# Four column tiles of 32 instead of two of 64 in every fp32 product of a recurrent kernel

## The edit

The helper's tile width is halved, so each fp32 product is four matmuls of 32 output features each instead of two of 64. Only the constant changes; the bf16 products and the one matmul that writes 32 partitions stay as they are.

```diff
-TILE = 64
+TILE = 32
```

## What the kernel has to compute

```python
def _tower(x, w_in, b_in, blocks):
    h = _leaky(x @ w_in + b_in)
    for w1, b1, w2, b2 in blocks:
        h = _leaky(_leaky(h @ w1 + b1) @ w2 + b2 + h)
    return h

def step(prev_delta, xk):
    fk, k = xk
    d = jnp.where(k == 0, fk[:, DELTA_IDX], jax.lax.stop_gradient(prev_delta))
    fk = fk.at[:, DELTA_IDX].set(d)
    fe = _tower(fk[:, :N_FLAT], fw_in, fb_in, flat_blocks)
    pe = _tower(fk[:, N_FLAT:], pw_in, pb_in, path_blocks)
    h = _leaky(jnp.concatenate([fe, pe], axis=-1) @ cw1 + cb1)
    delta = jax.nn.sigmoid(h @ cw2 + cb2)[:, 0]
    return (delta, delta)
```

## The kernel as it stood

| | before |
|---|---|
| time, median of 3 runs | 585.42 us (585.18 to 588.43) |
| span of the profiled execution, slowest core | 583.8 us |
| spans of the eight cores | 581.0 to 583.8 us |
| granted TensorE clock, both dies | 0.999 to 1.000 |
| TensorE matmuls | 564.2 us busy, 10561 instructions |
| TensorE weight loads | 427.4 us busy, 10561 instructions |
| VectorE | 421.1 us busy, 1683 instructions |
| ScalarE | 353.9 us busy, 1679 instructions |

### Its profile

One profiled execution on the slowest core, in us unless ns is written; L12 is line 12 of the kernel. 1 busy time (PEld: TensorE's weight loads), 2 busy tenths in 40 slices (PEclk: granted clock), 3 DMA queues, 4 the chain that ended last, 5 costly groups with the idle time before them and its releaser, 6 DMA issues.

```text
span 583.8 us, 26262 instructions; the slowest of 8 cores (581.0 to 583.8 us)
## 1 busy us (share of the span) xinstructions
PE 564.2 (97%) x10561; PEld 427.4 (73%) x10561; DVE 421.1 (72%) x1683; ACT 353.9 (61%) x1679; POOL 6.7 (1%) x5
## 2 busy tenths in 40 slices
PE   7999999999999999999999999999999999999997
PEld 3777777777777777777777777777777777777775
DVE  5777777777777777777777777777777777777762
ACT  2566666666666666666666666666666666666665
POOL 4000000000000000000000000000000000000000
PEclk9999999999999999999999999999999999999999
DMA  5000000000000000000000000000000000000000
GB/s 123 3 3 3 3 3 3 4 2 3 3 3 3 3 2 3 3 3 4 3 3 3 3 4 3 3 3 2 4 2 4 2 3 3 3 4 3 3 3 2
DMA packets 1548, 3.51 MB, mean 6 GB/s; under 512 B 578, under 2 KB 1122, under 8 KB 1412
## 3 DMA queue, kind: packets, MB, share of 16 engines
q1 hardware_dynamic: 948, 1.74, 1.4%
q10 hardware_dynamic: 480, 0.09, 0.1%
HBM read 1.80 MB, written 0.03 MB: 3 GB/s over the span
## 4 chain that ended last, share of the span: by engine, by line
PE 90%; ACT 5%; issue 2%; DMA 2%; DVE 0%; SPq 0%; ACTq 0%; DVEq 0%
PE ps_path L513 22%; PE ps_1a_2b L513 19%; PE ps_head L513 12%; PE ps_2a L513 12%; PE ps_out L513 10%; PE ps_1a_2b L552 8%; PE ps_1b L513 7%; ACT relu_1a L251 5%; DMA hidden_w<-hidden 2%; SPq L224 0%; ACT relu_2b L251 0%; ACT sigma L340 0%; DVE p_sum L384 0%; DVE made_columns L404 0%; ACT relu_1b L251 0%
## 5 line engine op out<-in xcount | busy, mean ns | idle before, releaser
L513 PE MATMUL ps_path<-x_all,in_w 128*64 128x128 f32 (+1 forms) x1000 | 85.2, 249 | 0.0
L426 DVE SCALAR_TENSOR_TENSOR res<-ps_1b,relu_1b 128x64 f32<-128x64 f32 x128 | 28.7, 224 | 58.6 <-ACT relu_1b L251 58.6
L251 ACT ACTIVATE relu_head<-ps_head 128x64 f32<-128x64 f32 x128 | 28.7, 224 | 55.7 <-PE ps_head L513 55.7
L251 ACT ACTIVATE relu_2a<-ps_2a 128x64 f32<-128x64 f32 x128 | 28.7, 224 | 55.2 <-PE ps_2a L513 55.2
L552 PE MATMUL ps_1a_2b<-warm 128*128 128x128 bf16 x254 | 61.7, 243 | 0.0
L251 ACT ACTIVATE relu_1a<-ps_1a_2b 128x64 f32<-128x64 f32 x128 | 28.7, 224 | 53.9 <-PE ps_1a_2b L513 53.9
L430 DVE SCALAR_TENSOR_TENSOR res<-ps_1a_2b,relu_2b 128x64 f32<-128x64 f32 x128 | 28.7, 225 | 45.0 <-ACT relu_2b L251 44.7
L513 PE MATMUL ps_1b<-relu_1a,hidden_w 128*64 128x64 f32 x512 | 42.9, 246 | 11.3
L513 PEld LDWEIGHTS ps_path<-x_all,in_w 128*64 128x64 f32 x1000 | 51.0, 138 | 0.6 <-issue 0.6
L417 DVE TENSOR_TENSOR most_in<-sigma,minus_ring 128x64 f32<-128x64 f32 x128 | 28.8, 225 | 30.9 <-ACT sigma L340 30.8
L513 PE MATMUL ps_path<-p_mid,hidden_w 128*64 128x128 f32 x512 | 50.3, 274 | 0.6 <-DVE x_ring L359 0.3
(11 more groups left out here) (137 smaller groups left out, 1452.4 us busy)
## 6 DMA issues: line engine op xcount, KB each, us to landing
x_all<-x SPq DMA_DIRECT2D x1, 390.0 KB
hidden_w<-hidden SPq DMA_DIRECT2D x2, 192.0 KB, 7.6
hidden_w<-hidden SPq DMA_DIRECT2D x1, 320.0 KB, 10.0
hidden_w<-hidden SPq DMA_DIRECT2D x2, 128.0 KB, 6.3
hidden_w<-hidden SPq DMA_DIRECT2D x1, 256.0 KB, 4.2
x_all<-x SPq DMA_DIRECT2D x1, 64.0 KB, 2.1
out<-delta SPq DMA_DIRECT2D x3, 8.0 KB
in_w<-inputs ACTq DMA_DIRECT2D x1, 32.0 KB, 2.3
```

Source lines behind the costliest of these rows:

```text
L251: return act.activation(dst, src, ACT.Relu, bias=0.0, scale=POS)
L426: dve.scalar_tensor_tensor(res1[:, :], z_1b, NEG, relu_1b[:, :], ALU.mult, ALU.add).then_inc(s_res1, 1)
L513: last = pe.matmul(dst[at:at + TILE, :], w[:, at:at + TILE], src, start=start, stop=True, skip_group_check=not start)
```

## Timing with the edit

The edit cost 11.2% of the run time.

| | before | after |
|---|---|---|
| time, median of 4 runs each | 585.98 us (585.18 to 588.43) | 653.52 us (647.4 to 655.25) |
| ratio to before | | 1.112 (95% interval 1.106 to 1.118) |
| spans of the eight cores, profiled execution | 581.0 to 583.8 us | 638.9 to 653.5 us |
| granted TensorE clock | 0.999 to 1.000 | 0.995 to 1.000 |
| TensorE loads and matmuls | 21122 | 41690 |

What follows compares the result with a forecast made beforehand. It took a chain of small dependent products, 90% of it on TensorE, as the bound. 27 ns less and 10 to 20 ns more on 762 products gave 5 to 13 us, partly swallowed: 576 us, 552 to 605 in 8 of 10 cases.

Steps and rivals of the forecast that it cites:

- The tiles stream side by side, so queued products keep their spacing.: Products following one another on TensorE: four tiles stream side by side as two do, with no longer spacing than 0.12 us.
- Each product that starts after a wait becomes 7 to 17 ns shorter: Six path products a step: net gain on 6 x 127 = 762 products, 5 to 13 us, some of it swallowed.
- 27 ns less by the halved first weight load: Products starting after a wait: a 32-column load ahead of the first pass takes about 27 ns from each.
- The strongest way to the other side: Issue of sixteen instructions a product: spacing 160 ns, 38 us more, 623 us; slower by over 1% had chance 0.28.
- 762 products: Products that start after a wait on the path, taken as six a step: 6 x 127.
- The doubled number of instructions costs 10 to 20 ns a product.: Twice as many loads and matmuls: two more tiles put a product's last one 10 to 20 ns later.

## Afterwards

### Why the prediction was wrong

The forecast was 576 us, from 552 to 605, and faster rather than slower. Measured was 653.52 us against 585.98. **The main cause: TensorE runs out of instructions.** Four tiles need 329 TensorE instructions a step in place of 169. They come in blocks of 256, and the changed kernel would use up a block in 3.41 us, while a block follows another every 3.7 to 3.8 us. At the borders of blocks TensorE stands still, 101 to 118 times by core for up to 1.2 us, and steps lose 57 to 70 us by it, while an undisturbed step is as short as before (4.39 us; 4.41 us before). The run that shows it took instructions away and left width, chain and clock as they were: with the path products (those of the tower that doesn't depend on the step before) cut to one of their four tiles the changed kernel had 269 instructions a step and took 592.66 us, beside 587.91 us for the kernel before on that chip. The run that shows it from the other side kept all instructions and gave each step 0.70 us more, by copies on ScalarE ahead of the sigmoid: with that delay two tiles took 677.05 us and four tiles 676.89 us.

- *The tiles stream side by side, so queued products keep their spacing.* Right: products of 64 columns start 0.11 us apart on four tiles (0.12 on two), products of 128 columns 0.22 us apart on both.
- *Each product that starts after a wait becomes 7 to 17 ns shorter: 27 ns less by the halved first weight load, 10 to 20 ns more by two more tiles.* Right up to the start of the last matmul, wrong from there on. The first pass did get 27 ns shorter (its matmul records last 243 ns in place of 270, and the second pass begins 80 ns after the first in place of 107), and the last of the matmuls starts 100 ns after the first in place of 113. The traces of the kernel before didn't give these 27 ns, though: they have a 32-column tile whose matmul starts 0.03 us after its load, and 64-column tiles whose matmul starts at once with the load, so that the size was a guess that came out right. But from the last matmul's start to ScalarE's it is now 286 ns in place of 269. From the first load to the activation, such a product takes 388 ns, where it took 384. The gain stood in the modelled end of the last record (0.32 us after the load in place of 0.34), which no reader of the result sees. How the 17 ns arise wasn't tried. The undisturbed step became 0.02 us shorter all the same. Behind two of these products stand a bf16 filler and the next product of the chain, and there it pays that the last matmul starts earlier: from the first matmul of the one product to the first of the other it is 411 and 438 ns, where it was 427 and 454. The step's 0.02 us are 2.5 us in all, where 5 to 13 us were forecast.
- *The strongest way to the other side: sixteen instructions for a product can't be issued in the 110 ns that eight take.* This was the right worry with the wrong mechanism. Within a block they are issued in that time. The limit is that of fetching, 256 instructions in about 3.7 us, and it shows over a whole step. The forecast gave this side 623 us, by 50 ns for each of 762 products; the loss is instead some 110 stalls of about half a microsecond.
- *The doubled number of instructions costs 10 to 20 ns a product.* This is the step that failed. The sum weighed the instructions product by product and put fetching them at nothing, without a reason; it cost 57 to 70 us. The page of before had the numbers: 85 instruction packets of 16 KB for 584 us. Twice as many make one every 3.5 us, and the step's length leaves no room for less. What a packet's round trip takes couldn't be read there, since TensorE had no stall before.

### What to carry to other kernels

Before splitting the work of a busy queue into more instructions, divide the step by the instructions in it: here 256 TensorE instructions in 4.2 us were fetched with no stall in one kernel and 13 to 20 in another, in 4.0 us with 9 to 17, and in 3.4 us with 101 to 118 stalls in 165 blocks. "Issue" gaps inside one product, at a fixed distance in instructions, are the mark of such starving, and the instruction queue's packet count beside the span warns of it beforehand. A gain read from the modelled end of a matmul's record has to be checked at the start of whoever reads the result, and a change of tile width in half of the products isn't half of the change, as it adds switches of width.

### What the runs showed of the hardware

- In the changed kernel a refill of TensorE's instructions was there 2.48 us (median of 882 stalls) after its packet's start, though the packet took 1.07 us, and the next packet started 1.24 us after the stall ended; so one block every 3.7 us was all that came.
- A switch of tile width, 32 to 64 or either to 128, puts the next matmul's start 0.15 us after the last one's where that has 64 columns (0.20 us where it has 128). Without a switch it is 0.04 to 0.05 us after 64 columns and 0.08 to 0.10 us after 128. With the chain's products on tiles of 32 and the path's on 64, eight switches a step, the kernel took 634.37 us, beside 588.14 us on the same chip for two tiles of 64 throughout.
- A product of one column on two tiles of 64, in a row of such, took as long as one of 64 columns: twelve matmuls, three products, in 0.35 us, 0.117 us each, at a granted clock of 1.00 (in the kernel whose fillers are such products on tiles of 64, 27.08 to 27.43 us on core 5). The same on four tiles of 32 took less, three products in 0.30 us with the switch back to 64 in it (in the kernel with ten such fillers a step).
- Without the bf16 fillers and with one-column products in place of wide ones, the granted clock fell to 0.50 between 24 and 41 us after the start, by core, though TensorE's records filled 19.70 of the 20 us in which it fell on core 2. Which of the two did it wasn't tried.
